# Paged attention on one core: key heads in groups of four, output stores among the page loads

**Profile.** How to read it: one execution, slowest core, us unless ns; L and a number is a source line. 1 busy time by engine, 2 the same in 40 slices (tenths; PEclk the granted TensorE clock), 3 DMA queues, 4 the chain that set the end, 5 groups by cost and what they waited for, 6 DMA issues and landing times. The chain is left out here.

```text
span 1493.7 us, 31423 instructions
## 1 busy us (share of the span) xinstructions
PE 1433.2 (96%) x9008; PEld 1278.4 (86%) x9008; DVE 1028.2 (69%) x2333; ACT 911.2 (61%) x2158; POOL 835.0 (56%) x1121
## 2 busy tenths in 40 slices
PE   6999999988999999999999999989999999999998
PEld 4878888878999999999999999978888788878886
DVE  8999999528999898989999998963331323253323
ACT  5878888737888787878888887863232223223321
POOL 7556565556787777777777878735000432652300
PEclk9999999999999999999999999999999999999999
DMA  5224233487888888889888888947420422362211
GB/s 165 86 85 163 91 142 139 134 295 247 271 269 273 276 278 273 252 280 291 283 273 277 276 277 280 330 162 283 169 84 0 148 88 75 114 227 70 95 57 50
DMA packets 193950, 284.85 MB, mean 191 GB/s; under 512 B 17377, under 2 KB 153313, under 8 KB 187874
## 3 DMA queue, kind: packets, MB, share of 16 engines
q1 hardware_dynamic: 163490, 184.20, 37.8%
q0 software_dynamic: 30400, 99.90, 19.4%
HBM read 239.99 MB, written 44.04 MB: 190 GB/s over the span
## 5 line engine op out<-in xcount | busy, mean ns | idle before, releaser
L843 PE MATMUL ps<-probs_t,v_pages 128*128 128x128 f32 x2048 | 272.8, 276 | 8.8 <-ACT probs_new_t L880 6.8
L843 PEld LDWEIGHTS ps<-probs_t,v_pages 128*128 128x128 f32 x2048 | 250.4, 193 | 13.1 <-ACT probs_new_t L880 7.6
L894 ACT ACTIVATE probs<-probs,low 128x544 f32<-128x544 f32 x256 | 192.0, 750 | 111.7 <-DVE low L938 111.2
L931 DVE TENSOR_TENSOR k_lo<-k_pages,k_hi 128x576 fp32r<-128x576 f32 x256 | 198.5, 776 | 49.2 <-ACT k_hi L871 49.2
L116 PE MATMUL ps<-k_hi,q_lo 128*128 128x272 f32 x512 | 172.1, 336 | 17.1 <-DVE k_lo L931 8.0
L938 DVE CUSTOM_DVE_ANT_0 probs<-ps,mask 128x544 f32<-128x544 f32 x256 | 183.0, 715 | 0.0
L871 ACT ACTIVATE k_hi<-k_pages 128x576 fp32r<-128x576 f32 x256 | 170.6, 668 | 12.0 <-DMA k_pages<-in_k_pages 11.2
L925 DVE TENSOR_SCALAR probs<-probs,inv 128x544 f32<-128x544 f32 x256 | 149.9, 585 | 38.0 <-PE ps L118 4.3
L116 PE MATMUL ps<-w_qkv_hi,x_lo 128*128 128x512 f32 x384 | 159.9, 416 | 10.9 <-POOL w_qkv_lo L599 9.6
L217 POOL DMA_INDIRECT v_pages<-in_v_rows,v_rows_now x128 | 131.5, 1027 | 58.5 <-issue 31.0
L204 POOL DMA_INDIRECT k_pages<-in_k_pages,k_rows_now x128 | 130.4, 1019 | 55.1 <-issue 28.9
(11 more groups left out here) (133 smaller groups left out, 3314.6 us busy)
## 6 DMA issues: line engine op xcount, KB each, us to landing
k_pages<-in_k_pages SPq DMA_DIRECT2D x384, 128.0 KB
q_scratch<-k_pages SPq DMA_DIRECT2D x8, 2048.0 KB, 7.3
q<-q_scratch SPq DMA_DIRECT2D x32, 512.0 KB
o_scratch<-o_t SPq DMA_DIRECT2D x32, 512.0 KB, 3.6
o_in<-o_scratch SPq DMA_DIRECT2D x16, 1024.0 KB, 8.8
w_qkv<-in_w_qkv SPq DMA_DIRECT2D x11, 1024.0 KB, 8.9
w_gu<-in_w_gu SPq DMA_DIRECT2D x22, 512.0 KB, 3.4
k_pages<-k_scratch SPq DMA_DIRECT2D x64, 128.0 KB
```

Source lines behind the costliest of these rows:

```text
L843: nc.tensor.matmul(dst, vg[n][:, c, h * D:h * D + D], pt[b][:, c, :], start=(c == 0), stop=False)
L894: nc.scalar.activation(p[:, :], p[:, :], ACT.Exp, bias=low[b][:, 0:1], scale=-1.0, accum_out=tot[b][:, :]).then_inc(exp_done, 1)
L931: nc.vector.tensor_tensor(k_lo[j % RING][:, :, :], kg[n][:, :, h, :], k_hi[j % RING][:, :, :], ALU.subtract)\
```

**Starting point.**

| | before |
|---|---|
| median of three runs, us | 1492.63 |
| the profiled execution: time, us | 1495.53 |
| the profiled execution: span, us | 1493.7 |
| granted TensorE clock, mean | 0.991 |
| busy share of the span: PE, PEld, DVE, ACT, POOL | 96%, 86%, 69%, 61%, 56% |
| 600 to 700 us, busy us: PE, DVE, ACT, POOL | 96.47, 91.77, 79.80, 76.78 |
| 600 to 700 us: share of the DMA engines, GB/s | 0.84, 267 |

**Reference program.**

```python
kc = k_cache[block_table].reshape(bsz, L, HK, D)      # L = 16 pages x 32 keys
vc = v_cache[block_table].reshape(bsz, L, HK, D)
k_all = jnp.concatenate([kc, k], axis=1)              # 512 cached + 32 new keys
v_all = jnp.concatenate([vc, v], axis=1)
valid = jnp.concatenate([valid_c, ones], axis=1)
scores = jnp.einsum('bqhd,bkhd->bhqk', q, k_all) * SCALE
probs = jax.nn.softmax(jnp.where(valid, scores, -1e+30), axis=-1)
o = jnp.einsum('bhqk,bkhd->bqhd', probs, v_all)
x = x + jnp.einsum('bse,de->bsd', o, Wo)
```

**Change tried.** Four heads of a sequence form a group. Each head's probabilities of the new keys are copied side by side into one 128 x 128 tile, which is transposed once and copied out once for the group. The new values are loaded as a block diagonal, so that the transposed tile of the group serves each of its heads. The four outputs of a group lie in one PSUM bank and are copied out by one instruction, 7 units behind instead of 4; the value products run 4 units behind the transposes instead of 1. The new keys are loaded and split once (one slot fewer), the mask has one buffer. On the queue of SyncE, four page numbers are read by one load, the output is stored in halves between the page loads, and new values are loaded one sequence later, in four parts.

```diff
-        "k": [sb(f"k_pages{n}", [P, NPP + 2, HK, PSIZE]) for n in range(2)],
+        "k": [sb(f"k_pages{n}", [P, NPP + 1, HK, PSIZE]) for n in range(2)],
...
+def page_numbers(nc, kv, b, j, count):
+    _, pages = nc.values_load_multi_w_load_instructions(kv["tab"][0:1, bass.ds(b * NPP + j, count)],
+                                                        engines=[mybir.EngineType.SP], min_val=0, max_val=PAGES - 1)
+    return pages
...
+        GROUP = 4
+        MIX_LAG = 4
-        k_hi = [sb(f"k_hi{n}", [P, NPP + 2, PSIZE], F32R) for n in range(RING)]
+        k_hi = [sb(f"k_hi{n}", [P, NPP + 1, PSIZE], F32R) for n in range(RING)]
+        pnew = [sb(f"probs_new{n}", [P, GROUP, SEQ]) for n in range(2)]
-        pt = [sb(f"probs_t{n}", [P, KCH, P]) for n in range(2)]
-        o = [sb(f"o_t{n}", [P, HK, P]) for n in range(2)]
+        pt = [sb(f"probs_t{n}", [P, KCH, P]) for n in range(MIX_LAG)]
+        o = [sb(f"o_t{n}", [P, GROUP, P]) for n in range(2)]
-        K_DMAS = KLOAD + 3
+        K_DMAS = KLOAD + 2
-        OUT_LAG = 4
+        OUT_LAG = MIX_LAG + 3
...
+                def load_v_new(b, n):
+                    by_head = lambda v: v.rearrange("s (g r d) -> s g r d", g=HALVES, r=GROUP)
+                    for r in range(GROUP):
+                        sp.dma_start(by_head(vn[n][r * SEQ:r * SEQ + SEQ, :])[:, :, r, :],
+                                     by_head(s["v"][bass.ds(b * SEQ, SEQ), :])[:, :, r, :]).then_inc(vn_in[n], 16)
...
+                def step(b, n):
+                    if late(b, 2):
+                        sp.wait_ge(k_lo_done, (b - 1) * HK)
+                        sp.wait_ge(q_lo_done, (b - 1) * HK)
+                    load_new(sp, s, kv, b, n)
+                    if late(b, 3):
+                        store(b - 3, 0)
+                    pages(b, n, 0, 4)
+                    if late(b, 3):
+                        store(b - 3, 1)
+                    values(b, n)
+                    pages(b, n, 4, 4)
+                    pages(b, n, 8, 4)
...
-                    wait(pe, o_done, u - 1)
-                    nc.tensor.transpose(ps[0:SEQ, (6 + b) * BANK:(6 + b) * BANK + P], src[:, NEW:NEW + SEQ], ident)\
-                      .then_inc(pt_done, 1)
+                def transpose_new(it, j):
+                    g = j // GROUP
+                    pe.wait_ge(pnew_done, it * UNITS + j + 1)
+                    wait(pe, o_done, it * GROUPS + g - 1)
+                    nc.tensor.transpose(mix_bank(g, 0), pnew[g % 2][:, :, :].rearrange("p r k -> p (r k)"), ident)\
+                      .then_inc(pn_done, 1)
...
                     for j in range(UNITS):
                         transposes(it, j)
-                        if j >= 1:
-                            mix(it, j - 1)
+                        if j % GROUP == GROUP - 1:
+                            transpose_new(it, j)
+                        if j >= MIX_LAG:
+                            mix(it, j - MIX_LAG)
...
-                    nc.scalar.activation(pn[b][0:SEQ, :], ps[0:SEQ, (6 + b) * BANK:(6 + b) * BANK + P], ACT.Copy)\
+                    if j % GROUP == GROUP - 1:
+                        g = j // GROUP
+                        act.wait_ge(pn_done, it * GROUPS + g + 1)
+                        wait(act, pv_done, (it * GROUPS + g - 1) * GROUP)
+                        nc.scalar.activation(pn[g % 2][:, :], mix_bank(g, 0), ACT.Copy).then_inc(pn_out, 1)
+                def copy_new(it, j):
+                    act.wait_ge(prob_done, it * UNITS + j + 1)
+                    if j % GROUP == 0:
+                        wait(act, pn_done, it * GROUPS + j // GROUP - 1)
+                    src = pr[j % PROBS][:, :].rearrange("p (g x) -> p g x", g=2)[:, :, 0:KHALF]
+                    nc.scalar.activation(pnew[j // GROUP % 2][:, j % GROUP, :].rearrange("p (g x) -> p g x", g=2), src,
+                                         ACT.Copy).then_inc(pnew_done, 1)
...
-                    nc.vector.tensor_copy(o[n][:, h, :], ps[:, at:at + P]).then_inc(o_done, 1)
+                    nc.vector.tensor_copy(o[g % 2][:, :, :].rearrange("p r x -> p (r x)"), mix_bank(g)).then_inc(o_done, 1)
```

More of the change, by code:

```diff
@@ L184, in load_new, with load_page @@
     sp.dma_start(kv["q"][n][:, :, :], s["q"][:, :, bass.ds(b * P, P)].rearrange("k d x -> d k x")).then_inc(kv["k_in"][n], 16)
[L185 to L192, removed]
+    sp.dma_start(kv["k"][n][:, 0, :, :].rearrange("d h k -> d (h k)"),
+                 s["k"][bass.ds(b, 1), :, :].rearrange("o d x -> d (o x)")).then_inc(kv["k_in"][n], 16)
+def page_numbers(nc, kv, b, j, count):
+    _, pages = nc.values_load_multi_w_load_instructions(kv["tab"][0:1, bass.ds(b * NPP + j, count)],
+                                                        engines=[mybir.EngineType.SP], min_val=0, max_val=PAGES - 1)
+    return pages
+def load_page(sp, a, kv, page, n, j):
     sp.dma_start(kv["k"][n][:, j + 1, :, :].rearrange("d h k -> d (h k)"),
@@ L354, in _ @@
                             load_new(sp, s, kv, b, b)
-                        for j in range((i - 1) * BY_STEP, min(i * BY_STEP, KLOAD)):
-                            if j >= 0:
-                                load_page(sp, a, t, kv, b, b, j)
+                        if i > 0:
+                            j = (i - 1) * BY_STEP
+                            for m, page in enumerate(page_numbers(nc, kv, b, j, min(BY_STEP, KLOAD - j))):
+                                load_page(sp, a, kv, page, b, j + m)
                 assert steps + LATE <= 2 * TILES
@@ L668, in attend @@
         vn, pn = kv["vn"], kv["pn"]
-        mask = [sb(f"mask{n}", [P, KEYS]) for n in range(2)]
+        mask = sb("mask", [P, KEYS])
         RING = 4
-        k_hi = [sb(f"k_hi{n}", [P, NPP + 2, PSIZE], F32R) for n in range(RING)]
-        k_lo = [sb(f"k_lo{n}", [P, NPP + 2, PSIZE], F32R) for n in range(RING)]
+        k_hi = [sb(f"k_hi{n}", [P, NPP + 1, PSIZE], F32R) for n in range(RING)]
+        k_lo = [sb(f"k_lo{n}", [P, NPP + 1, PSIZE], F32R) for n in range(RING)]
         q_hi = [sb(f"q_hi{n}", [P, P], F32R) for n in range(RING)]
@@ L690, in attend @@
         pt_done, pt_out, pv_done, o_done = sem("pt_done"), sem("pt_out"), sem("pv_done"), sem("o_done")
-        K_DMAS = KLOAD + 3
+        pnew_done, pn_done, pn_out = sem("pnew_done"), sem("pn_done"), sem("pn_out")
+        K_DMAS = KLOAD + 2
         UNITS = 2 * HK
@@ L695, in attend @@
         AHEAD = 3
-        OUT_LAG = 4
+        GROUPS = UNITS // GROUP
+        HALVES = HK // GROUP
+        OUT_LAG = MIX_LAG + 3
         K_AHEAD, K_REST, Q_AHEAD = 3, 2, 4
@@ L703, in score_banks, with mix_bank @@
             return two.rearrange("p (g x) -> p g x", g=2)[:, :, 0:WIDE]
-        CHUNK = [c // CPH * (WIDE + KHALF) + c % CPH * P for c in range(KCH)]
-        NEW = WIDE - KHALF
+        def mix_bank(g, r=None):
+            at = (6 + g % 2) * BANK
+            return ps[:, at:at + BANK] if r is None else ps[:, at + r * P:at + r * P + P]
+        CHUNK = [c // CPH * WIDE + KHALF + c % CPH * P for c in range(KCH)]
         def pairs(eng, body, last=False):
@@ L727, in _, with store @@
             def _(sp):
[L728 to L732, removed]
+                def store(b, half):
+                    sp.wait_ge(o_done, b * HALVES + half + 1)
+                    sp.dma_start(s["o"][half * GROUP:half * GROUP + GROUP, :, bass.ds(b * P, P)].rearrange("k d x -> d k x"),
+                                 o[half][:, :, :]).then_inc(o_st[half], 16)
@@ L735, in _ @@
+                def load_v_new(b, n):
[3 more added lines that the diff above has]
+                                     by_head(s["v"][bass.ds(b * SEQ, SEQ), :])[:, :, r, :]).then_inc(vn_in[n], 16)
                 for n in range(4):
                     sp.wait_ge(kv["v_out"][n], TILES // 2 * 16)
-                def body(it, first, last):
-                    for n in range(2):
[L740 to L761, removed]
@@ L763, in _, with pages, late, values @@
-                pairs(sp, body, last=True)
-                for n in range(2):
-                    store(PAIRS - 1, n)
+                def pages(b, n, first, count):
+                    for m, page in enumerate(page_numbers(nc, kv, b, first, count)):
+                        load_page(sp, a, kv, page, n, first + m)
+                def late(b, least):
+                    return not isinstance(b, int) or b >= least
+                def values(b, n):
+                    if late(b, 3):
+                        sp.wait_ge(pv_done, (b - 2) * HK)
+                    load_v_new(b - 1, 1 - n)
@@ new lines, in body @@
+                def body(it):
+                    for n in range(2):
+                        step(it * 2 + n, n)
+                step(1, 1)
+                body(1)
+                with sp.Fori(2, PAIRS) as it:
+                    body(it)
+                for half in range(HALVES):
+                    store(BATCH - 3, half)
+                values(BATCH, 0)
+                for n in range(2):
```

(86 more changed lines are left out.)

**Predicted.** The prediction took VectorE to bound attention, TensorE just behind. 256 heads times 0.15 us gave 38 us, less 4 us for the end and 4 us for mutual delays, leaving 30 us: 1463 us, between 1448 and 1482.

**Effect.** The kernel now needs 4.1% more time.

The changed kernel takes 1553.49 us (median of four runs, 1552.34 to 1556.06) against 1492.81 us: a ratio of 1.041, with a 95% interval of 1.038 to 1.044. It is 61 us slower, where 30 us less had been forecast.

What follows compares the result with a forecast made beforehand.

Steps and rivals of the forecast that it cites:

- VectorE bounds attention at 2.55 us per head, TensorE is just behind, and 0.15 us less work on VectorE makes a head 0.15 us shorter: Attention: the output copy saves VectorE 0.11 us per head, the key remainder 0.04; over 256 heads 38 us less.
- The forecast head of 2.40 us: Attention, per head: VectorE's 2.55 us less 0.15, still setting the pace above TensorE's 2.36.
- The two engines hold each other up more often, 4 us: Attention: VectorE at 2.40 and TensorE at 2.36 us per head delay each other more often; 4 us taken off the gain.
- The copy of 512 columns costs a quarter each head: VectorE's output copy: 0.68 us for four heads, counted as 0.17 per head, 0.11 less than before.
- Four products after the last transpose cost 4 us: End of attention: four value products follow the last transpose instead of one, three more of about 1.2 us each.
- The way to the slower side: Page queue: stores ahead of key pages; half of 32 batches waiting 3.2 us lose 51 us, about 1510 us; slower 0.09.

**Why the prediction was wrong.**

The change made the kernel 61 us slower (1553.5 against 1492.8 us), where 30 us less was forecast. The main cause is the place of the value gather. To let the value products run four heads behind, GpSimd asks for the 2 MB of values of a sequence four heads later, and there they share the DMA engines with the last eight key pages of the next sequence. The last key load then lands 6.1 us behind the last page's issue instead of 1.8. With the two gathers of GpSimd exchanged, so that the values are asked for earlier and the four gathered key pages later, the changed kernel took 1510.3 us: 43 of the 61 us are this order. With a quarter of the value bytes and every instruction in its place it took 1521.0 us: 32 us are the bytes themselves. The same cut in the kernel before changed nothing (1492.8 us).

The late pages reach TensorE through GpSimd, which splits the queries and cannot begin a sequence's splits before its pages are there. The first three columns are means per sequence of eight heads between 400 and 900 us; the last two are totals of that window, of waits over 0.1 us ahead of TensorE's weight loads. All are in us:

| | a sequence | GpSimd's own work | GpSimd waits for others | TensorE waits for query splits | for normalization |
|---|---|---|---|---|---|
| before | 20.5 | 20.2 | 0.3 | 12.4 | 0 |
| before, a quarter of the value bytes | 20.5 | 20.3 | 0.2 | 18.1 | 0 |
| changed | 22.0 | 20.3 | 1.7 | 36.9 | 15.2 |
| changed, a quarter of the value bytes | 21.3 | 20.6 | 0.7 | 31.7 | 16.3 |
| changed, gathers exchanged | 20.8 | 20.7 | 0.1 | 30.9 | 15.6 |

GpSimd's own work is its splits and gathers with the short gaps while it issues them; of the 1.7 us that it waits in the changed kernel, 1.0 is for pages.

Step by step:

- *VectorE bounds attention at 2.55 us per head, TensorE is just behind, and 0.15 us less work on VectorE makes a head 0.15 us shorter.* This is the step that failed for the gain. The work did shrink as sized: the copy of four outputs takes 683 ns (0.68 was said), the key remainder 722 ns (730 was said). But 2.55 us was not VectorE's own time. A head in which nothing was late took it 2.35 us before and 2.36 after, as the chain minimum, exponential, reciprocal, normalization, next minimum stayed. TensorE's round took 2.43 to 2.45 us in 157 of 195 heads before, and it waited for no normalization there. Most of its waiting was for the query splits of GpSimd (12.4 of 21.8 us). This engine, which the forecast left out, was at work for 20.2 of the 20.5 us of a sequence, 2.53 us per head, and the change takes nothing from its list. The forecast head of 2.40 us would have asked it to do a sequence in 19.2 us; in the five kernels of the table it took 20.2 to 20.7. In line with this, with the value bytes cut in both, the changed kernel was 28 us slower than the old one (1521.0 and 1492.8), not 30 faster. That GpSimd held the gain back is read from the traces and not tested: no run made its work smaller, and how far it could have gone faster stays open (with the gather moved in the old kernel, at 1738.8 us, it took 19.5 us per sequence, as its splits ran faster there).
- *The two engines hold each other up more often, 4 us.* This was too small. TensorE waited 15.2 us for normalizations in 46 heads between 400 and 900 us after the change, and not at all before.
- *The copy of 512 columns costs a quarter each head.* It falls on one head in four whole, and on these heads nothing hides it: they took 2.58 instead of 2.35 in the quickest cases. An average over four heads is not what each head's wait sees.
- *Four products after the last transpose cost 4 us.* About right: from the last row minimum to the last product it is 9.6 us after and 6.4 before.
- *The way to the slower side: pages come late, since the stores stand ahead of them.* Pages did come late: GpSimd waited for them 38.8 us in 20 places and ScalarE 17.0 us in 10 (6.8 and 11.2 us before, in 3 places each). The reason given was not the one that was shown; the prediction never looked at the engine that issues the gathers, though the change moves one of them in one line. What the stores among the pages cost was not isolated: with all pages issued first the kernel took 1808.0 us, because the output tiles, halved by the change, then waited for their store.

The quarter cut takes only bytes away, so sharing the DMA engines is shown to cost 32 us. In the changed kernel, while values and last pages are both under way, the windows read (DMA share and GB/s at the end of the row, the granted clock ahead of them, TensorE's busy time first):

```profile
712.00:716.00 4.00, 1.78 (x16) 1.62 (x15) 2.57 (x7) 3.24 (x8) 3.53 (x7) 1.00 0.95 339
716.00:720.00 4.00, 4.00 (x23) 4.00 (x22) 1.98 (x4) 0.75 (x3) 1.51 (x4) 0.57 0.78 295
```

and before, while values and the next sequence's first loads are under way:

```profile
716.00:720.00 4.00, 4.00 (x37) 3.98 (x36) 3.82 (x11) 3.10 (x9) 2.99 (x7) 1.00 1.03 335
```

The engines were as full before as after (shares of 1.03 and 0.95). What differs is whom the values delay: before, the first loads of a sequence, whose last page lands only 18.8 us after the first load is issued; after, the last pages, for which GpSimd waits. The Trainium skill, page "DMA: Bandwidth & Descriptors", section "Issuing engines are not separate DMA queues", says that transfers started by the sync and the gpsimd engine run on the same 16 DMA engines and interleave. The trace agrees: pages issued by SyncE landed 6.1 us behind their issue instead of 1.8 when GpSimd's gather moved.

Open: the other 11 us that the exchange brings beyond the cut, and the 17 us by which the exchanged kernel is still slower than before. Of these, 3 us are the longer end. For the rest the table names candidates that no run separated: GpSimd's own work is 20.7 us per sequence there instead of 20.2, it waits for next to nothing, and TensorE waits 30.9 us for its splits between 400 and 900 us instead of 12.4. ScalarE's copy of the transposed probabilities is another: it now waits for the value products of four heads back, which TensorE runs behind the same head's transposes, 50.8 us between 400 and 900 us in the changed kernel and 42.8 with the gathers exchanged, where the old kernel showed no such wait. SyncE still waits 98 us for the query splits; that this costs time was only argued, since putting that wait behind the pages (1580.6 us) made the query load itself the last to land.

**What to carry to other kernels.**

When a change lengthens a lag, follow every wait that frees a buffer to the transfer behind it, and lay that transfer's new place beside the other queues: a load that cost nothing beside transfers that have time can cost 32 us or more beside the last pages. Before a saving is priced on one engine, compare what a head takes on each engine with the mean: here 2.35 us on VectorE and 2.43 on TensorE where nothing was late, and 2.53 on GpSimd on the mean, against 2.55. Then look which engine the others wait for. For an engine that issues gathers, count the gaps between them as its work; GpSimd's busy share between 400 and 900 us was 78%, and yet it had 0.3 us of 20.5 to spare. Price a step that runs once in four turns on the turn in which it runs.

**What the runs showed that was not expected.**

A stall cost more than its length on TensorE. In the changed kernel it waited 2.38 us for a query split of GpSimd, from 712.8 to 715.2 us, and in the stretch after it, 716 to 720 us, the granted clock was 0.57 of 2.4 GHz, so for most of it the lower of its two levels, 1.2 GHz. The same eight weight loads, in that stretch and one unit later:

```profile
716.60 1.83 PEld L896 LDWEIGHTS ps<-probs_t,v_pages 128*128 128x128 f32 x8
...
720.44 0.97 PEld L896 LDWEIGHTS ps<-probs_t,v_pages 128*128 128x128 f32 x8
```

Over 400 to 900 us the mean granted clock was 0.98 against 0.99 before, so this is a small part of the loss; with the gather moved in the old kernel (1738.8 us), where TensorE waited for values in every sequence, it was 0.86.
